# The last five weight pieces of a gated transformer block arrive through GpSimd's DMA queue, cast on the way

## The edit

SyncE loads the first 48 pieces only. GpSimd's own DMA queue loads the last five (14 tiles, 896 KB of int32) straight into the fp16 ring, the DMA casting int32 to fp16. GpSimd begins once piece 40, the first of four 384 KB pieces, has landed, and the ring slot of each is free. ScalarE and VectorE no longer cast these five, and TensorE waits for their arrival instead of for the casts.

```diff
+TAIL_PIECES = 5
+TAIL_BEHIND = 8
...
+        TAIL = PIECES - TAIL_PIECES
+
         def sync_program(sp):
...
-            for p in range(PIECES):
+            for p in range(TAIL):
...
             nc.gpsimd.partition_all_reduce(max_out[:, :], max_in, P, RMAX).then_inc(scale_max, 1)
+
+            pool.wait_ge(piece_in[TAIL - TAIL_BEHIND], 16)
+            for p in range(TAIL, PIECES):
+                pool.wait_ge(piece_used, ring_user(p) + 1)
+                pool.dma_start(w16[:, ring_slot(p), 0:piece_words(p)], piece_source(p)).then_inc(piece_in[p], 16)
...
-                pe.wait_ge(dve_cast, p + 1)
+                if p < TAIL:
+                    pe.wait_ge(dve_cast, p + 1)
+                else:
+                    pe.wait_ge(piece_in[p], 16)
                 for t in range(tiles):
                     f = jj * nf + first + t
-                    if t == tiles // 2:
+                    if t == tiles // 2 and p < TAIL:
 
                         pe.wait_ge(act_cast, p + 1)
...
-            for p in range(2, PIECES):
+            for p in range(2, TAIL):
                 cast(p)
```

## The computation

```python
def _L0_xattn_ref(x1, x2, ...):          # fake-quantized matmul
    return jnp.matmul(fake_quant(x1), fake_quant(x2))

def _L0_ffn_ref(x, gate_t, up_t, down_t, gate_s, up_s, down_s):
    # x is (1024, 1024); gate_t, up_t are (3584, 1024) and down_t (1024, 3584), int32 in {-1, 0, 1}
    gate_out = x_flat @ (gate_t.astype(jnp.float32) * gate_s[:, None]).T
    up_out = x_flat @ (up_t.astype(jnp.float32) * up_s[:, None]).T
    hidden = jax.nn.silu(gate_out) * up_out
    return hidden @ (down_t.astype(jnp.float32) * down_s[:, None]).T

x = x + tanh(g_xattn[0]) * _L0_xattn_ref(_layernorm(x), ctx_4096, ...)
x = x + tanh(g_ffn[0]) * _L0_ffn_ref(_layernorm(x), ...)
```

## Baseline

| | |
|---|---|
| device time, median of three | 156.4 us |
| profiled execution, its time / its span | 155.66 / 154.3 us |
| spans of the eight cores | 152.8 to 154.3 us |
| TensorE matmul busy | 94.1 us (61%) |
| VectorE / ScalarE busy | 89.8 us (58%) / 79.6 us (52%) |
| GpSimd busy | 4.5 us (3%) |
| SyncE's DMA queue, share of the 16 engines | 96.1% |
| HBM read | 48.80 MB, 320 GB/s over the span |

### Profiler output for the unedited kernel

One profiled execution on the slowest core, in us unless ns is written; L12 is line 12 of the kernel. 1 busy time (PEld: TensorE's weight loads), 2 busy tenths in 40 slices (PEclk: granted clock), 3 DMA queues, 4 the chain that ended last, 5 costly groups with the idle time before them and its releaser, 6 DMA issues.

```text
span 154.3 us, 1995 instructions; the slowest of 8 cores (152.8 to 154.3 us)
## 1 busy us (share of the span) xinstructions
PE 94.1 (61%) x673; PEld 62.5 (40%) x673; DVE 89.8 (58%) x210; ACT 79.6 (52%) x118; POOL 4.5 (3%) x10
## 2 busy tenths in 40 slices
PE   0000698037999996566448655756476647676674
PEld 0000343035788884454336434544322112233253
DVE  0776898989489967447375365553654231243253
ACT  3077995556068766355454455535545243325453
POOL 1001008000000000000000000000000000000000
PEclk9999999955699999999999999999999999999999
DMA  5999999999999999999999999999999999999982
GB/s 171 260 278 308 341 327 331 319 357 350 312 359 357 297 342 348 329 338 350 342 357 333 342 346 338 329 321 350 319 314 310 342 357 332 350 329 331 331 285 82
DMA packets 8795, 49.44 MB, mean 320 GB/s; under 512 B 977, under 2 KB 1873, under 8 KB 3794
## 3 DMA queue, kind: packets, MB, share of 16 engines
q1 hardware_dynamic: 8786, 49.32, 96.1%
HBM read 48.80 MB, written 0.52 MB: 320 GB/s over the span
## 4 chain that ended last, share of the span: by engine, by line
DMA 58%; PE 20%; issue 10%; ACT 5%; DVE 5%; POOL 1%; POOLq 0%; DVEq 0%
DMA stage<-in_down 41%; DMA stage<-in_gate_up 17%; PE ps L293 11%; PE ps L263 6%; ACT w L340 3%; PE ps L315 2%; PE ps L273 1%; DVE x_row L573 1%; DVE stats L422 1%; ACT a_q L355 1%; ACT aT L360 1%; PE ps L252 1%; DVE gate L479 0%; ACT y_parts L376 0%; DVE y L580 0%
## 5 line engine op out<-in xcount | busy, mean ns | idle before, releaser
L293 PE MATMUL ps<-xT,w 128*128 128x256 f16 x448 | 54.5, 281 | 20.8 <-ACT w L340 19.9
L340 ACT CAST w<-stage 128x1024 f16<-128x1024 int32 (+5 forms) x53 | 45.7, 866 | 41.2 <-DMA stage<-in_down 21.8
L468 DVE CAST w<-stage 128x1024 f16<-128x1024 int32 (+5 forms) x53 | 30.7, 581 | 50.0 <-DMA stage<-in_down 25.2
L293 PEld LDWEIGHTS ps<-xT,w 128*128 128x128 f16 x448 | 43.7, 101 | 31.5 <-ACT w L340 13.1
L315 PE MATMUL ps<-w,hid 128*128 128x512 f16 (+1 forms) x112 | 23.8, 354 | 13.0 <-DVE w L468 11.8
L315 PEld LDWEIGHTS ps<-w,hid 128*128 128x128 f16 x112 | 9.7, 97 | 27.0 <-DVE w L468 18.1
L395 ACT ACTIVATE silu<-gate,gs_eff 128x128 f32<-128x128 f32 x28 | 9.7, 394 | 16.8 <-DVE gate L479 16.8
L323 ACT ACTIVATE stage<-stage,x_row,der 128x1024 f32<-128x1024 f32 x8 | 9.5, 1232 | 4.4 <-DMA stage<-in_ctx 4.4
L479 DVE TENSOR_REDUCE up<-ps 128x256 f32<-128x512 f32 x14 | 9.6, 685 | 2.6 <-PE ps L293 2.2
L252 PE MATMUL ps<-ident,a_q 128*128 128x128 f16 x8 | 1.0, 308 | 15.7 <-ACT a_q L355 15.7
L479 DVE TENSOR_REDUCE gate<-ps 128x256 f32<-128x512 f32 x14 | 9.5, 680 | 0.0
(11 more groups left out here) (69 smaller groups left out, 41.1 us busy)
## 6 DMA issues: line engine op xcount, KB each, us to landing
stage<-in_gate_up SPq DMA_DIRECT2D x28, 1024.0 KB, 24.1
stage<-in_down SPq DMA_DIRECT2D x7, 1024.0 KB, 27.4
stage<-in_ctx SPq DMA_DIRECT2D x4, 1024.0 KB, 12.6
stage<-in_down SPq DMA_DIRECT2D x5, 768.0 KB, 24.6
stage<-in_down SPq DMA_DIRECT2D x4, 384.0 KB, 18.0
stage<-in_down SPq DMA_DIRECT2D x4, 256.0 KB, 10.1
x_row<-in_x SPq DMA_DIRECT2D x1, 543.5 KB, 4.0
stage<-in_down SPq DMA_DIRECT2D x2, 192.0 KB, 10.2
```

Of the source, the lines that this page charges most:

```text
L293: mm = pe.matmul(ps[:, bank + a, j * 2 * P:(j + 1) * 2 * P], weights[:, a, k, :], xT[:, k, :, :].rearrange("p m c -> p (m c)"), start=(k = ...
L340: nc.scalar.copy(w16[:, ring_slot(p), mine], stage[:, (p + CTX_SLOTS) % STAGE, mine]).then_inc(act_cast, 1)
L468: V.tensor_copy(w16[:, ring_slot(p), mine], stage[:, (p + CTX_SLOTS) % STAGE, mine]).then_inc(dve_cast, 1)
```

## A guess before measuring

The prediction took the kernel to be bound by its loads where the change acts. To 156.4 us it added 1.4 us for SyncE's delayed last piece and took off 0.4 us of cast: 157.4 us, range 155.7 to 159.2.

## Timing with the edit

Run time went up by 0.76%.

The change makes the kernel slower: 157.92 us, the median of 20 runs (156.58 to 158.94), against 156.57 us of 20 runs before (155.95 to 157.18). The ratio is 1.0076, with a 95% interval of 1.0058 to 1.0094.

What follows compares the result with a forecast made beforehand.

Steps and rivals of the forecast that it cites:

- the loads bound this stretch: From 142 to 149 us the DMA engines are busy 99 to 101% at 321 to 328 GB/s; the compute engines have gaps.
- the date of the last byte hardly moves: End of the loads: the same bytes are read from HBM, so the last still lands at about 151 us.
- descriptors start near 144 us and the two queues share evenly: GpSimd's tail loads begin near 144 us and split the engines about equally with the 2,048 KB left on SyncE's queue.
- half of the 2.8 us coming ahead: The tail's 0.92 MB take 2.8 us at 328 GB/s; some half goes before SyncE's last piece, plus 1.4 us.
- The forecast delay of 1.4 us: SyncE's last piece, with its own matmuls and the tail's 28 behind it, comes 1.4 us later.
- The net of plus 1.0 us by order alone: At the kernel's end: plus 1.4 us of delay less 0.4 us of cast, added to 156.4 us.
- 0.4 for the cast: Only the very last removed cast is on the path: 0.26 us on VectorE and its handover, some 0.4 us saved.
- the tail might start so late that SyncE's last piece keeps its date and only the cast is saved: Strongest opposing case: GpSimd's transfers start late or get a small share, tail lands by 151 us, 155.9 us; no own chance.

## Looking back

### Why the direction and the size came out, and several steps did not

The main cause of the 1.35 us lost: the five tail pieces ride on the engines that still have to bring SyncE's last pieces, and both come late. Two limits then end the kernel at nearly the same time. First, SyncE's last piece (192 KB) is cast later (150.7 instead of 149.1 us on the median core of the two traces), and 34 matmuls stand behind it. Second, the last weights of all land later (152.85 instead of 151.18 us), and TensorE cannot end before their own matmuls: it ended 0.70 us after that landing on all eight cores before, and 0.44 to 0.48 us after it on seven of eight with the change. On top of this, 0.6 us of the loss is TensorE's clock on the slowest core (below).

With the same five loads carrying an eighth of the bytes, the last cast was at 149.4 us and the kernel took 156.09 us, 1.8 us less than the change and 0.45 us less than before; this lifts both limits at once. With the five loads on ScalarE's hardware queue, without a cast on the way, the loss stayed (median core 155.35 us, against 154.4 before and 155.05 with the change), so it is not the price of software queue or cast alone.

Point by point:

- That the loads bound this stretch: borne out. The engines' share stayed at 0.99 to 1.12 from 142 to 149 us.
- That the date of the last byte hardly moves, the bytes being the same, so that only the order of arrival can cost: wrong. The last weights landed 1.7 us later between the traces. One part is that the new loads cost the engines more time (3.3 us of all sixteen, against 2.5 us for the same bytes on ScalarE's hardware queue). Besides, the engines were not full at the end: on the slowest core 72% from 150 to 151 us and 38% from 151 to 152 us, with tail pieces still to land. Why they were not, and how the 1.7 us divide, stays open.
- That descriptors start near 144 us and the two queues share evenly, half of the 2.8 us coming ahead: wrong in its parts, and the errors nearly cancelled. On the slowest core GpSimd's packets began in earnest after 146 us, and from 147 to 150 us took 65 to 96% of the engines' time, SyncE's 46% and then 5%. By the time SyncE's last piece was cast, GpSimd's queue had moved 0.42 of its 0.46 MB, nine tenths and not half. But before, too, much of the tail came ahead of that piece: when it had landed (149.3 us on the slowest core), 0.54 MB were left on SyncE's queue, 0.26 MB of them the last two stores, so at least 0.64 of the tail's 0.92 MB had moved. The transfers of one queue overlapped, though they landed in order. The forecast delay of 1.4 us stands against 1.6 us between the two traces. The trace of before was a quick run, its median core 0.5 us under that kernel's usual one, and that of the change 0.2 us above its own, so about 0.9 us for the cast, and 1.0 us for the last landing, are nearer (estimates from these numbers).
- The net of plus 1.0 us by order alone, 1.4 less 0.4 for the cast: the median core, which shows it, lost 0.7 us (154.4 to 155.05). The delay was put too high, by about 0.4 us. The removed cast took 0.26 us off the way from the last landing to TensorE's end (0.70 to 0.44). The estimated 1.0 us of later landing less 0.26 us is the 0.7 us.
- What was missing is the clock. On the slowest core of the profiled run TensorE stood idle for 1.07 us ahead of SyncE's last piece; its granted clock was 1.00 (2.4 GHz) until 149 us, 0.81 from 149 to 152.4 and 0.60 from 152.4 to 155, so part of that stretch at 1.2 GHz. Its last 34 matmuls took 3.71 us, against 2.11 us on a core that kept 1.00. The kernel's time is that of the slowest core, which stood 1.5 us above the median core instead of 0.6 to 0.8. With unused matmuls in TensorE's last gaps no core's clock fell there, and the kernel took 157.3 us: some 0.6 of the 1.35 us is the clock (0.1 to 1.0 by the intervals of the two kernels), and 0.7 us is the late arrival.
- That the tail might start so late that SyncE's last piece keeps its date and only the cast is saved (155.9 us; 156.0 by the forecast's own 0.4): the date was kept, at 149.5 us, when GpSimd began 4 us later, but the kernel then took 159.45 us, since the tail itself landed last. Begun some 11 us earlier, with the tail in place by 149.4 us, it took 158.82 us, with SyncE's last cast at 153.0 us on the median core. Each shifted start eased one limit and made the other worse, and both lost more than the chosen one.

The forecast of 157.4 us was thus near 157.92 us partly by luck: a delay put too high made room for a clock that was absent from it, and the delay itself came from wrong assumptions that nearly cancelled.

How the two queues share the engines: the traces show both served at once, with GpSimd's loads and with ScalarE's, but not in even shares of the time (82.6% for GpSimd's queue against 4.6% for SyncE's from 149 to 150 us). The Trainium skill, in "DMA: Bandwidth & Descriptors" (Queues, rings and completion order), says that each DMA engine takes the queues it has work for in turn, a packet at a time. The traces agree that both are served; that the turns were even they do not show.

Open: why the clock falls on one core and not on another. A core that kept 1.00 had waited 1.45 us ahead of the same piece, longer than the one whose clock fell. With the early start, SyncE's last piece came late although the tail was in place and the engines' share had dropped (0.42 from 149 to 152.4 us on the slowest core); that some of the 16 engines lagged is a guess.

### What to carry to other kernels

On engines that were full a second queue added no bandwidth: it changed who arrives when, and the last byte came no sooner (here 1.7 us later). So price such a change by two dates, that of the last piece of the old queue with the work behind it, and that of the last landing of all; moving the start of the new loads by 4 or by 11 us only traded one against the other. Price a removed cast by what it takes off the very end, here 0.26 us. On eight cores look at the slowest core apart from the median one: here a new gap of 1 us near the end cost one core its clock, and that core is the time.

### What was not expected of the hardware

GpSimd's casting loads were slow to land even when small or nearly alone. With an eighth of the bytes (32 and 16 KB of int32 each, written as 16 and 8 KB) they took 4.5 to 5.8 us on the slowest core. At full size (256 and 128 KB of int32), begun 4 us later, when SyncE's queue was running dry, they took 4.6 to 5.0 us. The Trainium skill, in "DMA: Bandwidth & Descriptors" (Anatomy of one DMA — SWDGE (gpsimd) path), fits 2.0 us plus the bytes at 436 GB/s. That makes an estimate of some 2.1 us for the small loads, which took more than twice that, under load and with a cast, and the measurement decides.

The same 0.92 MB read cost the engines more time with the cast than without. The queue rows of the page after, and of the kernel with the five loads on ScalarE's hardware queue (packets, MB, share of 16 engines over the span):

```profile
q0 software_dynamic: 720, 0.46, 2.1%
```

```profile
q10 hardware_dynamic: 720, 0.92, 1.6%
```

That is 3.3 us of all sixteen engines (2.1% of 156.7) against 2.5 us (1.6% of 157.8), though half the bytes are written. All eight cores show it: 2.1 to 2.2% with the cast, 1.6 to 1.8% without.
